# x kept in eight places until its residual, the adjacency matrix in a shared tile, and a new order of all engines' steps

## What was changed

`x_in` gets eight places, and a batch's x stays in its place until the residual has read it, so that the second load and `x_res` are gone; a load into a place waits for the residual of eight batches earlier. The adjacency matrix is loaded into the second half of layer 3's `prob` tile, which `adj_t` shares already, instead of a tile of its own, and the general form of the network, which needs it again, loads it again; that form's `lrelu` moves to `moments_row`. The lists of all five engines are new. Those of SyncE and GpSimd are shown whole, of TensorE's the lines around `mlp2.11`; the other lists are left out.

```diff
--- before.py
+++ after.py
@@ -16,7 +16,7 @@
-X_DEPTH = 3
+X_DEPTH = 8
...
     "sync": """
-        load.0 load.1 load_t.0 weights load.2 load.3 load.4 load_t.3 weights_rest load.5 load.6 row0.3 load.7 load.9
-        load_t.4 row0.4 row0.5 load_t.5 load.8 load.10 load_t.6 row0.6 load.11 load_t.7 row1.3 row0.8 row0.7 row0.9
-        row1.4 load_t.8 load.12 row1.5 load.14 row2.2 load.13 load_t.9 row0.10 row2.3 row3.1 row2.4 row0.11 row2.5
-        row1.6 row3.2 load_t.10 load.15 row1.7 load_t.12 load_t.11 row0.12 row3.3 row0.13 row1.8 row3.4 row2.6
-        row1.9 row3.5 row2.7 row1.10 load_t.13 row3.6 row2.8 load_t.15 row2.9 row3.7 row1.11 row0.14 row2.10 row1.12
-        load_t.14 row0.15 row3.8 row1.13 row3.9 row2.11 row3.10 row2.12 row1.14 row3.11 row1.15 row3.12
+        load.0 load.1 load_t.0 weights load.2 load.3 load.4 load_t.3 weights_rest load.5 load.6 row0.3 load_t.4
+        load.7 row0.4 load_t.5 row0.5 row0.6 row0.7 load_t.6 row1.3 load_t.8 load.8 load_t.7 row1.4 row0.8 row1.5
+        load.9 load_t.9 row2.2 row2.3 row0.9 row3.1 load_t.10 load.10 row2.4 row1.6 row2.5 row3.2 load.11 row0.10
+        row1.7 row0.11 load_t.11 row3.3 load.12 row1.8 row0.12 row3.4 row2.6 load_t.12 load.13 row1.9 row3.5 row2.7
+        row1.10 load_t.13 load.14 row3.6 row0.13 load.15 row2.8 row2.9 row3.7 row1.11 row0.14 row2.10 load_t.14
+        load_t.15 row1.12 row3.8 row0.15 row1.13 row3.9 row2.11 row3.10 row2.12 row1.14 row3.11 row1.15 row3.12
     """,
     "gpsimd": """
-        max1.0 max1.1 max1.2 load_again.0 load_again.1 max1.3 max2.0 max2.1 move.2 max1.4 load_again.2 move_in.2
-        move.3 max3.0 move_in.3 max1.5 max2.2 move.4 load_again.3 max3.1 move_in.4 max2.3 move.5 move_in.5 max2.4
-        load_again.4 max2.5 max1.6 result.0 max1.7 max3.2 move.6 max3.3 move_in.6 max1.8 result.1 load_again.5
-        max3.4 max2.6 move.7 max1.9 result.2 move_in.7 max3.5 max1.10 max2.7 load_again.6 move.8 load_again.7
-        result.3 move_in.8 result.4 load_again.8 max3.6 move.9 move_in.9 max2.8 move.10 result.5 max2.9 max3.7
-        load_again.9 move_in.10 max1.11 max1.12 max2.10 max3.8 result.7 move.11 load_again.11 max1.13 load_again.10
-        max3.9 result.6 move_in.11 move.12 move_in.12 max2.11 max3.10 max2.12 max2.13 result.9 load_again.12 max1.14
-        result.8 max1.15 max3.11 max3.12 load_again.13 load_again.15 max2.14 result.10 load_again.14 max3.13 max2.15
-        result.11 result.13 max3.14 max3.15 result.12 result.14 guard result.15
+        max1.0 max1.1 max1.2 max1.3 max2.0 max2.1 move.2 max1.4 move_in.2 move.3 max3.0 move_in.3 max1.5 max2.2
+        max2.3 max3.1 move.4 move_in.4 move.5 result.0 move_in.5 max2.4 max1.6 max3.2 max2.5 max1.7 move.6 max3.3
+        max1.8 move_in.6 max3.4 result.1 max2.6 move.7 max1.9 move_in.7 max3.5 max1.10 result.2 max2.7 result.3
+        move.8 result.4 move_in.8 max3.6 move.9 move_in.9 result.5 max2.8 move.10 max2.9 max3.7 max1.11 move_in.10
+        max2.10 max1.12 max3.8 move.11 max1.13 result.6 max3.9 move_in.11 move.12 move_in.12 max2.11 max3.10
+        result.7 result.8 max2.12 max1.14 max1.15 max2.13 max3.11 max3.12 result.9 result.10 max2.14 max3.13
+        result.11 max2.15 max3.14 max3.15 result.13 result.12 result.14 guard result.15
     """,
...
     "tensor": """
...
-        att2_1.10 turn2.9 h1_2.13 h1_3.13 h3_0.9 h3_1.9 att1_0.12 att1_1.12 att1_2.12 att1_3.12 turn_o2.10 mlp1_0.14
-        mlp1_1.14 att3_0.8 att3_1.8 mlp2.11 att1_0.13 att1_1.13 h2_0.11 h2_1.11 att1_2.13 att1_3.13 att3_0.9
...
+        att2_0.10 turn2.9 att2_1.10 h3_0.9 h3_1.9 att1_0.12 att1_1.12 att1_2.12 att1_3.12 att3_0.8 att3_1.8
+        turn_o2.10 mlp2.11 mlp1_0.14 mlp1_1.14 h2_0.11 h2_1.11 att1_0.13 att1_1.13 att1_2.13 turn2.10 att1_3.13
...
@@ -327,7 +325,6 @@
         whand_sb = sb("whand_sb", [P, 1, D + 3])
         wl1_sb = sb("wl1_sb", [P, 1, D + 3])
         turned_w = sb("turned_w", [P, 6, P])
-        adj_sb = sb("adj_sb", [P, C, N], i32)
         has_edge = sb("has_edge", [P, C])
         empty = sb("empty", [P, C])
         empty_arg = sb("empty_arg", [P, C])
@@ -338,7 +335,6 @@
         guard_flag = sb("guard_flag", [P, 1], i32)
 
         x_in = sb("x_in", [P, X_DEPTH, C, D])
-        x_res = sb("x_res", [P, 2, C, D])
         stats = sb("stats", [P, 2, 2, C, 6])
 
         moments_n = sb("moments_n", [P, 2, 32])
@@ -403,11 +399,12 @@
 
 
         adj_t_sb = gat3.prob[:, 0].bitcast(i32)
+        adj_sb = gat3.prob[:, 1].bitcast(i32)
 
         bound = mask_t
         score = gat1.y[:].rearrange("p (s c) d -> p s (c d)", s=2)
         prob_n = gat1.e[:].rearrange("p (s c) d -> p s (c d)", s=2)
-        lrelu = adj_sb[:, 0:2].bitcast(fp32)
+        lrelu = moments_row[:].rearrange("p s c m i -> p s (c m i)")[:, :, 0:N]
         minus_max = sb("minus_max", [P, 2, 1])
 
         bank = [ctx.enter_context(nc.psum_tensor(f"bank{k}", [P, 512], fp32)) for k in range(8)]
@@ -448,11 +445,7 @@
 
         waited = {name: semaphore(f"waited_{name}") for name in ("dve", "pool", "sp")}
         x_loaded = slots("x_loaded")
-        xres = {first: slots(f"xres_loaded{first}", range(B) if first < 0 else ()) for first in (0, -1)}
         results = {first: slots(f"stored{first}", range(B) if first < 0 else ()) for first in (0, -1)}
-
-        def xres_loaded(b):
-            return xres[-1 if b.passed else 0]
 
         def stored(b):
             return results[-1 if b.passed else 0]
@@ -530,7 +523,7 @@
         lock_step = [
             "load", "stats1", "root1", "norm1", "turn1", "mlp1_0", "mlp1_1", "h1_0", "h1_1", "h1_2", "h1_3", "max1",
             "args1", "row1", "prob1_0", "prob1_1", "prob1_2", "prob1_3", "att1_0", "att1_1", "att1_2", "att1_3",
-            "elu1_0", "elu1_1", "z_0", "z_1", "mlp2", "load_again", "h2_0", "h2_1", "max2", "args2", "row2",
+            "elu1_0", "elu1_1", "z_0", "z_1", "mlp2", "h2_0", "h2_1", "max2", "args2", "row2",
             "prob2_0", "prob2_1", "prob2_2", "prob2_3", "att2_0", "att2_1", "elu2", "turn_o2", "x1", "norm2", "root2", "root2n",
             "turn2", "h3_0", "h3_1", "max3", "args3", "row3", "prob3_0", "prob3_1", "prob3_2", "prob3_3", "att3_0", "att3_1",
             "elu3", "result",
@@ -640,11 +633,6 @@
 
 
         def late_transfers(queue, general):
-            def load_x_again(b):
-                if b.first > 0:
-                    queue.wait_ge(*x1_ready.two_back(b))
-                queue.dma_start(x_res[:, b.slot], x_v[b.n]).then_inc(xres_loaded(b).sem(b), 16)
-
             def store(b):
                 rest = slice(0, C)
                 if not general and b.n == B - 1:
@@ -655,7 +643,6 @@
                 queue.dma_start(out_v[b.n][:, rest], y_out[:, b.slot, rest]).then_inc(stored(b).sem(b), 16)
 
             return {
-                "load_again": load_x_again,
                 "result": store,
             }
 
@@ -676,10 +663,9 @@
 
             def load_x(b):
                 if b.passed:
-                    sp.wait_ge(*normed_ready[0].two_back(b))
+                    sp.wait_ge(*x1_ready.two_back(b))
                 elif b.n >= X_DEPTH:
-                    former_b = Batch.nth(b.n - X_DEPTH)
-                    sp.wait_ge(*(normed_ready if turned(former_b) else stats_done)[0].at(former_b, C))
+                    sp.wait_ge(*x1_ready.at(Batch.nth(b.n - X_DEPTH), 2))
                 if not b.passed and b.n > 1:
                     sp.wait_ge(*x_loaded.two_back(b))
                 sp.dma_start(x_in[:, b.of(X_DEPTH)], x_v[b.n]).then_inc(x_loaded.sem(b), 16)
@@ -731,6 +717,8 @@
                              L.scratch[b.slot].rearrange("(o n) -> o n", o=1).broadcast_to([P, N])).then_inc(
                     s.row_loaded.sem(b), 16)
 
+            if general:
+                sp.dma_start(adj_sb[:], adj.rearrange("(c p) j -> p c j", c=C)).then_inc(s_adj, 16)
             return {
                 "weights": load_first,
                 "weights_rest": load_rest,
@@ -1071,6 +1059,7 @@
                     s_mc, 1)
 
             def bounds():
+                dve.wait_ge(s_adj, 32)
                 nc.vector.tensor_scalar(bound[:], adj_sb[:], 0.0, 1e38, ALU.is_gt, ALU.mult).then_inc(s_mask, 1)
                 dve.wait_ge(s_mask, MASKS + 1)
                 nc.vector.tensor_scalar(bound[:], bound[:], MASKED, None, ALU.add).then_inc(s_mask, 1)
@@ -1161,12 +1150,12 @@
                     out=gat2.u[:, r], in0=bank_of("turn_o2", b)[:].rearrange("p (c n) -> p c n", c=C)[:, r], scalar=-1.0,
                     in1=gat2.u[:, r], op0=ALU.add, op1=ALU.add).then_inc(v_ready.sem, 2 // parts)
                 dve.wait_ge(*v_ready.at(b, done))
-                dve.wait_ge(*xres_loaded(b).landed(b))
+                dve.wait_ge(*x_loaded.landed(b))
                 if b.first > 0:
                     dve.wait_ge(*y_ready.two_back(b))
                     dve.wait_ge(*normed_ready[1].two_back(b))
                 nc.vector.scalar_tensor_tensor(out=x1[:, b.slot, r], in0=gat2.u[:, r], scalar=0.0,
```

(83 more changed lines are left out.)

141 lines of the change are left out of this document (53 added, 88 removed).

## The computation

```python
def gat(inp, adj_mask, W, a):                  # cut: f1, f2 are inp @ W @ a's two halves
    e = leaky_relu(f1[:, :, None] + f2[:, None, :], 0.2)
    if adj_mask is not None:
        e = where(adj_mask[None] > 0, e, -9e15)
    return elu(softmax(e, axis=2) @ (inp @ W))

h = maximum(layernorm(x), 0)
r = relu(h @ mlp1_w + mlp1_b)
r = elu(gat(r, None, W_fc, a_fc)) + r          # layer 1, width 256
r = relu(r @ mlp2_w + mlp2_b)
r = relu(elu(gat(r, adj, W_hand, a_hand)) + r) # layer 2, width 128
x = x + r                                      # first residual
h = maximum(layernorm(x), 0)
x = x + gat(h, adj, W, a)                      # layer 3, width 128
```

## Baseline

| what | value |
|---|---|
| median of three runs | 431.6 us (431.28 to 431.81) |
| profiled execution, its own time | 432.93 us |
| its span in the profile | 431.1 us |
| mean granted TensorE clock | 0.991 |
| TensorE (PE) busy | 406.7 us, 94% |
| VectorE (DVE) busy | 358.2 us, 83% |
| ScalarE (ACT) busy | 316.9 us, 73% |
| GpSimd (POOL) busy | 85.3 us, 20% |
| DMA traffic | 47.93 MB |

### Profiler output for the unedited kernel

The page is one execution under the profiler, slowest core; times in us unless marked ns, Lnnn a source line. Parts: engine busy times, 40 slices in busy tenths (PEclk is TensorE's granted clock), DMA queues, the critical chain, the costliest instruction groups (busy, mean ns, idle before and its releaser), DMA issues. The chain is left out here.

```text
span 431.1 us, 8586 instructions
## 1 busy us (share of the span) xinstructions
PE 406.7 (94%) x2460; PEld 344.5 (80%) x2460; DVE 358.2 (83%) x1227; ACT 316.9 (73%) x764; POOL 85.3 (20%) x141
## 2 busy tenths in 40 slices
...
GB/s 183 279 125 149 148 121 100 139 173 103 176 145 99 124 75 124 134 114 167 53 130 173 115 146 99 77 121 150 149 72 25 55 94 51 49 56 46 25 27 52
DMA packets 30227, 47.93 MB, mean 111 GB/s; under 512 B 4960, under 2 KB 14816, under 8 KB 30176
## 3 DMA queue, kind: packets, MB, share of 16 engines
...
HBM read 37.23 MB, written 10.09 MB: 110 GB/s over the span
## 5 line engine op out<-in xcount | busy, mean ns | idle before, releaser
L1609 PE MATMUL bank<-ext,prob 128*128 128x129 f32 x1024 | 121.4, 276 | 2.0 <-DVE prob L1265 1.8
L1609 PEld LDWEIGHTS bank<-ext,prob 128*128 128x128 f32 x1024 | 118.4, 192 | 5.7 <-DVE prob L1265 2.4
L1513 PE MATMUL bank<-ext,prob 128*128 128x257 f32 x512 | 116.2, 381 | 1.1 <-DVE prob L1238 1.1
L1513 PEld LDWEIGHTS bank<-ext,prob 128*128 128x128 f32 x512 | 95.8, 191 | 17.4 <-issue 2.5
L1265 DVE SCALAR_TENSOR_TENSOR prob<-prob,square,mask_t 128x512 f32<-128x512 f32 x98 | 69.4, 741 | 2.0 <-ACT prob L906 1.8
L1502 PE MATMUL bank<-wfc_sb,o_t 128*128 128x259 f32 x256 | 61.8, 382 | 0.4 <-ACT o_t L838 0.4
...
L906 ACT ACTIVATE prob<-row,square 128x512 f32<-128x512 f32 x78 | 52.2, 716 | 5.2 <-DMA row<-row_scratch 5.1
L1502 PEld LDWEIGHTS bank<-wfc_sb,o_t 128*128 128x128 f32 x256 | 46.7, 190 | 10.7 <-issue 4.9
L958 ACT ACTIVATE e<-y,minus_one 128x512 f32<-128x512 f32 (+1 forms) x70 | 48.0, 688 | 1.7
L1319 DVE SCALAR_TENSOR_TENSOR u<-e,y 128x512 f32<-128x512 f32 (+1 forms) x70 | 43.6, 636 | 5.9 <-ACT e L962 2.6
L950 ACT ACTIVATE y<-bank,recip 128x128 f32<-128x128 f32 x128 | 38.5, 367 | 13.4 <-DVE recip L1311 9.2
...
...
## 6 DMA issues: line engine op xcount, KB each, us to landing
...
```

What stands on the lines that cost most here:

```text
L1513: last = nc.tensor.matmul(filled[:, 0:H + 1], gat1.targets(b, t, c), gat1.features_and_one(b, t), start=(t == 0), stop=(t == C - 1))
L1609: last = nc.tensor.matmul(filled[:, e * (D + 3):e * (D + 3) + D + 1], L.targets(b, t, c), L.features_and_one(b, t), start=(t == 0), stop=( ...
```

## Timing with the edit

Change in run time: -1.1%.

The changed kernel took 425.51 us (423.95 to 426.22, four runs) against 431.71 us for the kernel before in the same series: a ratio of 0.9893 with a 95% interval of 0.9852 to 0.9934, 6.2 us less in the medians. A second series of the same two kernels gave 0.9883 (0.9819 to 0.9947). The profiled execution took 426.22 us and its span is 424.4 us, 6.7 us shorter than the span before.

A forecast was written before the change was run, and what follows sets the result against it. TensorE was taken as the bound, busy 406.7 of 431.1 us. Two thirds of 3.5 us (stall and lower clock) gave 2.3 us, the rest nothing: 431.6 - 2.3 = 429.3 us, range 426.0 to 433.2.

The forecast's parts named there:

- the two terms that the 2.3 us were made of: TensorE's 1.83 us idle ahead of mlp2.11 and about 1.7 us of lower clock after it; two thirds of 3.5 us counted.
- I put the rest of the new order at nothing either way: All five engines' lists: apart from the wait ahead of mlp2.11, their new order was forecast to gain and lose nothing.
- Most of the second loads delay nothing that TensorE waits for: GpSimd: of 16 removed loads, 256 KB and 0.77 us issue each, only those for batches 11 and 10 cost TensorE time.
- The stall ahead of mlp2.11: TensorE idles 1.83 us until batch 11's block transfer lands; two second loads stand ahead of its issue at 301.94 us.
- The doubt that I had put beside the term: mlp2.11 now precedes 1.88 us of batch 14's mlp1 that partly covered the landing; the transfer still follows a layer 3 maximum.
- The half clock behind it: Right after the wait ahead of mlp2.11, TensorE's granted clock is 0.83 instead of 1.00 over 10 us, costing about 1.7 us.
- Head and tail: TensorE's idle 4.8 us in the first 20 us and 11.7 in the last 31, claimed untouched by the second load of x.
- The later loads into x_in cost nothing: Loads of x into the eight places of x_in have eight batches of lead, so they were forecast to cost nothing.
- The way to the slower side: Earlier mlp2.11 keeps a wait of 1.83 + 1.88 us with clock loss, plus further gaps: 434 us; chance of slower 0.27.

## Looking back

### Why the prediction was right about the side and short in size

Predicted were 429.3 us, with a range of 426.0 to 433.2 us; measured 425.5 us. The side was right, the fall was 6.2 us in the medians (4.6 us by the ratio) instead of 2.3, and the median lies half a microsecond under the range. The side was right by luck as far as the mechanism goes: the two terms that the 2.3 us were made of, a stall and a half clock behind it, gave nothing, and what was put at nothing, the rest of the new order and the second loads away from that stall, accounts for the fall.

**The main cause.** TensorE, busy 94% of the span before and with the same 2460 matmuls after the change, waits less. Its total idle time fell from 24.4 to 18.6 us in the first pair of traces, 5.8 of the 6.7 us of span, and from 20.8 to 18.6 us in a second pair, 2.2 of 3.4 us. Most of it went between 40 and 400 us (7.9 to 3.4 us, and 4.9 to 3.4 us). The other 1.2 us of the second pair are shorter busy time of the same matmuls, which no run explains. Two parts of the change make the kernel shorter, in like measure, each measured alone: the new lists with all second loads left in took 0.9919 of the time before (0.9885 to 0.9953, about 3.5 us), and leaving out 14 of the 16 second loads in the old lists took 0.9936 (0.9901 to 0.9972, about 2.8 us). Their product, 0.9856, is within the intervals what the whole change gave (0.9893 and 0.9883).

**"I put the rest of the new order at nothing either way."** This is the step that failed first. The order alone is worth about 3.5 us. Between 40 and 400 us TensorE is idle for 7.9 and 4.9 us in two traces of the kernel before, for 3.9 us in the one trace with the new lists alone, and for 3.4 us in both traces of the changed kernel. What in the lists does it is known only in part. Two maxima that stood behind block additions (`move_in`) on GpSimd, 0.8 and 1.1 us of idle TensorE, looked like a good share; with just these two moved ahead, in the old lists, both gaps went and the kernel was 1.0042 of the time before, because TensorE then stood 1.94 us at the next block transfer and its clock fell behind it. So a gap that is closed by itself moves on to the next landing. That the new lists gain because they give TensorE other work at all of these places fits the traces (one gap of 0.65 us between 40 and 300 us) but wasn't isolated further, and stays open.

**"Most of the second loads delay nothing that TensorE waits for."** Priced too low: the loads alone are worth about 2.8 us. In the one place that I had named, the stall was 1.05 us when they were left out, against 1.83 and 1.42 us in two traces of the kernel before. The traces don't resolve where the rest lies, since the kernel before differs from itself by 3 us of idle time from one trace to the next. The prediction also counted only the transfers and their issues: three of the loads make GpSimd itself wait for a residual, 13.6 us in all, with everything behind them in its list. Whether the transfers, their issues or these waits cost the time wasn't separated.

**The stall ahead of mlp2.11, up to 1.83 us.** These are the four matmuls of TensorE that need what the block addition of batch 11 (`move_in.11`) brings. It stayed, with 1.86 and 1.83 us in two traces of the changed kernel. The doubt that I had put beside the term came true: the two loads ahead of the block addition are gone, but mlp2.11 stands ahead of 1.88 us of work that used to cover the landing, and the block addition waits 4.80 us for its blocks to land. It also wasn't worth what it seemed. With mlp2.11 moved behind that work the wait of 1.86 us went, and the time stayed the same (ratio 0.9883 against 0.9893 and 0.9883; the span fell by 0.4 us), with 0.87 us of it coming back at the next step.

**The half clock behind it, 1.7 us.** The size of such a fall was right where it appears: the granted clock is 0.83 over 10 us. That it belongs to the kernel before was wrong: of 49 further timed runs of that kernel only six have a mean clock as low as 0.992. A second trace of the same kernel has a stall of 1.42 us in the same place and no fall; the changed kernel has 1.86 and 1.83 us and none either. 12 spare transposes that filled the stall kept the clock up there, and the kernel was not measurably faster (0.9991, 0.9944 to 1.0037). So this term can't be booked to the change. It belonged to the profiled execution, whose 432.9 us was above all three timed runs (431.3 to 431.8 us).

**Head and tail, "neither is touched".** Nearly right. Idle time in the first 20 us fell by 0.7 us, but matmuls there ran longer at the low clock: with the same steps ahead of them, the first four mlp1 matmuls took 1.98 us in one trace of the kernel before, 3.29 in the other, and 3.37 and 3.62 in two of the changed kernel. In the kernel before, the slow start put TensorE 1.8 us behind (a step begins at 98.04 instead of 96.26 us). It varies within one kernel; that the new order has no part in it isn't shown, since it came in all four traces with the new lists and in one of five with the old. The tail's idle time went from 11.7 to 11.1 us.

**"The later loads into x_in cost nothing."** Right as far as the trace shows: no wait of TensorE or VectorE is ended by a landing of x in the changed kernel.

**The way to the slower side** was that the stall grows and more of its kind appear. It didn't happen in the changed kernel, but it is what the two maxima moved ahead did to the old lists: 1.94 us of idle time with a fall of the clock behind it in the trace, and a mean clock of 0.991 or 0.992 in 11 of 12 runs.
